# Attention inside tokens: blocks of four tokens as a diagonal left factor, values moved from PSUM

**Profile.** One profiled execution on the slowest core, in us unless ns is written; L12 is line 12 of the kernel. 1 busy time (PEld: TensorE's weight loads), 2 busy tenths in 40 slices (PEclk: granted clock), 3 DMA queues, 4 the chain that ended last, 5 costly groups with the idle time before them and its releaser, 6 DMA issues. The chain is left out here.

```text
span 2603.4 us, 40509 instructions
## 1 busy us (share of the span) xinstructions
PE 2452.1 (94%) x13940; PEld 2051.2 (79%) x13940; DVE 1491.1 (57%) x2998; ACT 1123.7 (43%) x2653; POOL 911.0 (35%) x927
## 2 busy tenths in 40 slices
PE   7999999999999999889999997998899979999977
PEld 6888888888888888668888885786778857888855
DVE  5666666666666666656666665323334454666654
ACT  4444444444444444454455443101025534566532
POOL 6333333333333332144344422223223324455432
PEclk9999999999999999989999998998989989999988
DMA  4111111111111100021111101101830010000001
GB/s 131 39 39 38 38 38 38 38 38 38 38 38 38 38 14 9 28 88 42 41 43 53 40 1 49 49 32 41 163 47 0 0 63 13 16 28 13 1 15 47
DMA packets 82169, 102.04 MB, mean 39 GB/s; under 512 B 8608, under 2 KB 57888, under 8 KB 82080
## 3 DMA queue, kind: packets, MB, share of 16 engines
q1 hardware_dynamic: 82080, 100.86, 13.6%
HBM read 92.45 MB, written 8.39 MB: 39 GB/s over the span
## 5 line engine op out<-in xcount | busy, mean ns | idle before, releaser
L106 PE MATMUL proj<-self_w_lo,self_hT_hi 128*128 128x512 f32 (+1 forms) x1024 | 353.4, 345 | 0.0
L108 PE MATMUL proj<-self_w_hi,self_hT_hi 128*128 128x512 f32 (+1 forms) x1024 | 346.5, 338 | 0.0
L107 PE MATMUL proj<-self_w_hi,self_hT_lo 128*128 128x512 f32 (+1 forms) x1024 | 345.8, 338 | 0.0
L391 POOL TENSOR_TENSOR self_ms<-self_ss,self_epsilon 128x4 f32<-128x4 f32 x128 | 69.1, 540 | 546.9 <-DVE self_ss L464 542.7
L107 PEld LDWEIGHTS proj<-self_w_hi,self_hT_lo 128*128 128x128 f32 x1024 | 195.2, 191 | 24.3
L106 PEld LDWEIGHTS proj<-self_w_lo,self_hT_hi 128*128 128x128 f32 x1024 | 195.0, 190 | 23.9
L108 PEld LDWEIGHTS proj<-self_w_hi,self_hT_hi 128*128 128x128 f32 x1024 | 194.7, 190 | 21.5
L542 ACT ACTIVATE self_sq<-self_tok 128x512 f32<-128x512 f32 x128 | 80.7, 631 | 292.1 <-DVE self_tok L457 292.1
L553 ACT ACTIVATE self_probs<-scores,self_nmax 128x256 f32<-128x256 f32 x256 | 121.6, 475 | 187.2 <-DVE self_nmax L473 187.2
L1521 POOL TENSOR_SCALAR latent_probs<-latent_probs,latent_rsum 128x320 f32<-128x320 f32 x128 | 137.4, 1086 | 170.0 <-DVE latent_rsum L1579 170.0
L603 PE MATMUL scores<-self_kT,self_qT 128*128 128x256 f32 x512 | 150.4, 381 | 3.6 <-ACT self_probs L553 2.8
(11 more groups left out here) (348 smaller groups left out, 6775.5 us busy)
## 6 DMA issues: line engine op xcount, KB each, us to landing
self_raw<-in_L_attn_Wq_dram SPq DMA_DIRECT2D x16, 512.0 KB, 3.9
self_raw<-in_L_attn_Wk_dram SPq DMA_DIRECT2D x16, 512.0 KB, 4.9
self_raw<-in_L_attn_Wv_dram SPq DMA_DIRECT2D x16, 512.0 KB, 6.6
self_raw_o<-in_L_attn_Wo_dram SPq DMA_DIRECT2D x16, 512.0 KB, 7.2
context_raw_q<-in_L_xattn_q_dram SPq DMA_DIRECT2D x8, 1024.0 KB, 5.4
context_raw_o<-in_L_xattn_o_dram SPq DMA_DIRECT2D x8, 1024.0 KB, 5.1
experts_raw<-in_L_experts_dram SPq DMA_DIRECT2D x8, 1024.0 KB, 5.2
latent_raw<-in_L_xattn_q_dram SPq DMA_DIRECT2D x4, 768.0 KB, 4.7
```

What stands on the lines that cost most here:

```text
L106: pe.matmul(out, a_hi, b_lo, start=start, stop=False)
L107: pe.matmul(out, a_lo, b_hi, start=False, stop=False)
L108: return pe.matmul(out, a_hi, b_hi, start=False, stop=stop)
```

**Starting point.**

| | us |
|---|---|
| median of three runs (lowest to highest) | 2607.26 (2604.63 to 2610.79) |
| the profiled execution: its own time | 2605.2 |
| its span in the trace | 2603.4 |
| TensorE busy in the span | 2452.1 (94%) |
| VectorE / ScalarE / GpSimd busy | 1491.1 / 1123.7 / 911.0 |
| mean granted clock of TensorE | 0.969 |

**Computes.**

```python
def _L1_attn_ref(hidden_states, wq, bq, wk, bk, wv, bv, wl, bl):
    H, D = (32, 16)
    q = (hidden_states @ wq.T + bq).reshape(B, S, H, D)
    k = (hidden_states @ wk.T + bk).reshape(B, S, H, D)
    v = (hidden_states @ wv.T + bv).reshape(B, S, H, D)
    scores = jnp.einsum('bshd,bstd->bsht', q, k) / np.sqrt(D).astype(np.float32)
    probs = jax.nn.softmax(scores, axis=-1)
    context = jnp.einsum('bsht,bstd->bshd', probs, v).reshape(B, S, E)
    return context
...
x = x + _L1_attn_ref(_layernorm(x, axis=-1), L1_attn_wq, L1_attn_bq, ...)
```

**Modification.** The tags, the tagged slots, the three cleared spread tiles, the loop of idle products and the probabilities' turn on TensorE go. Only q and k go through DRAM; their spread tiles now hold the two halves of the 256 positions on 64 partitions each, so each spreading DMA is cut in two. The weights of v are reordered on the host by dimension, and ScalarE and VectorE move v from PSUM into a tile by batch and head. The four tokens at one position, one of each batch, make one product: the left factor holds the four batches' queries as diagonal blocks, made by multiplying the spread tile with a column that is one on the batch's own partitions and zero elsewhere (two batches on ScalarE, two on GpSimd); the right factor is the four batches' keys, 32 columns. Values are blocked in the same way on GpSimd. A loop of eight blocks (16 positions of either half) replaces the 64 units; VectorE turns the probabilities in squares of 32x32. The way back takes eight heads at a time.

```diff
-        self.proj = [bank(f"proj{i}") for i in range(RING)]
         several = lambda name, n: ctx.enter_context(nc.psum_tensor(name, [P, n, D], F32))
-        self.scores = several("scores", RING)
+        self.quad = several("quad", 2 * RING)
+        self.proj = [self.quad[:, i, :] for i in range(RING)]
+        self.scores = self.quad[:, RING:2 * RING, :]
...
+    HALF = SEQ // QC
+    ROWS = B * DH
+    WIDE = DH + 1
+    BLOCK = D // H
+    BLOCKS = HALF // BLOCK
     HPC = P // DH
-    LAG, DEEP = 2, 4
-    IDLE_PRODUCTS = 44
     HALVES = T // D
-    BACK = D // P
+    BACK = 8
+    PER_BANK = BACK // RING
+    BACKS = QC * H // BACK
+    ON_ACT = range(0, B // 2)
     FIRST_W = range(2, 2 + KC)
+    V = 2
...
+        own = sb("own", [P, 2, B])
+        nmax = sb("nmax", [P, RING, QC * BLOCK])
+        rsum = sb("rsum", [P, RING, RING, PER_BANK * B])
+        spread = [sb(f"spread_{n}", [P, H, HALF]) for n in "qk"]
+        context = sb("context", [B * WIDE, H, SEQ])
+        values = sb("values", [P, SEQ, WIDE])
+        query_blocks = sb("query_blocks", [P, RING, BLOCK, B, H])
+        value_blocks = sb("value_blocks", [P, RING, QC, BLOCK, B, WIDE])
...
+        shifted = sb("shifted", [P, RING, QC * D])
+        probs = sb("probs", [P, RING, QC * D])
+        probsT = sb("probsT", [P, RING, QC, BLOCK, H])
+        part = shifted[:].rearrange("p r (c n) -> p (r c) n", n=D)[:, 0:RING, :]
+        core.h = stage[:, 0, :].rearrange("p (a d) -> p a d", a=2)
...
+        score_of = lambda m: core.quad[:, m % 2 * QC:(m % 2 + 1) * QC, :]
+        by_token = lambda tile: tile.rearrange("p (n h) -> p n h", h=H)
+        use_of = lambda j, c, i: (j * KC + c) * HALVES + i
+        moves = lambda c, i, dds: [(dd, i * B // HALVES + b, b, c * HPC // 2 + dd) for dd in dds for b in range(B // HALVES)]
+
+        def value_places(c, i, bank, dds):
+
+
+            for dd, batch, b, d in moves(c, i, dds):
+                yield (bank[dd * H:(dd + 1) * H, b * SEQ:(b + 1) * SEQ], bias[dd * H:(dd + 1) * H, V, c:c + 1],
+                       values[batch * H:(batch + 1) * H, :, d])
+
+        def masked(m, b):
+
+
+            return query_blocks[:, m % 2, :, b, :], spread[0][:, :, tokens(m)].rearrange("p h t -> p t h"), \
+                own[:, 0, b:b + 1]
+
+        def back_bank(n):
+            return core.turns[:] if n % 2 == 0 else core.quad[:, 0:RING, :]
...
+                    for s in range(QC):
+                        for b in range(B):
+                            at = s * ROWS + b * DH
+                            sp.dma_start(spread[j][at:at + DH, c * HPC:(c + 1) * HPC, :],
+                                         scratch[j].rearrange("(h d) t -> d h t", d=DH)
+                                         [:, c * HPC:(c + 1) * HPC, b * SEQ + s * HALF:b * SEQ + (s + 1) * HALF])\
+                                .then_inc(spread_loaded[j], 16)
...
-                sp.wait_ge(zeroed, 3)
                 last = None
-                for j in range(3):
+                for j in range(V):
                     for c in range(KC):
...
-                for j in range(3):
-                    pool.memset(spread[j][:], 0.0).then_inc(zeroed, 1)
-                pool.memset(values[:], 0.0).then_inc(zeroed, 1)
-                pool.wait_ge(zeroed, 4)
...
+                pool.memset(values[:, :, DH:WIDE], 1.0).then_inc(ones_ready, 1)
+                pool.wait_ge(consts_loaded, 64)
+
+                def mask_queries(m):
+                    if m == 0:
+                        pool.wait_ge(spread_loaded[0], 16 * B * QC * KC)
+                    if m >= RING:
+                        pool.wait_ge(score_ready, m - 1)
+                    for b in range(B):
+                        if b not in ON_ACT:
+                            out, source, own_rows = masked(m, b)
+                            ins = pool.tensor_scalar(out, source, own_rows, None, ALU.mult)
+                    ins.then_inc(queries_pool, 1)
+
+                def place_values(m):
+                    if m == 0:
+                        pool.wait_ge(ones_ready, 1)
+                        pool.wait_ge(proj_free, use_of(3, 0, 0) + RING)
+                        pool.wait_ge(v_moved, KC * HALVES)
+                    if m >= RING:
+                        pool.wait_ge(out_ready, (m - 1) * QC)
+                    for s in range(QC):
+                        at = s * HALF + m * BLOCK
+                        for b in range(B):
+                            ins = pool.tensor_scalar(value_blocks[:, m % 2, s, :, b, :], values[:, at:at + BLOCK, :],
+                                                     own[:, 1, b:b + 1], None, ALU.mult)
+                        ins.then_inc(values_placed, 1)
+
+                mask_queries(0)
+                mask_queries(1)
+                for m in range(BLOCKS):
+                    place_values(m)
+                    if m + RING < BLOCKS:
+                        mask_queries(m + RING)
...
+                            if j < V:
+                                ins = dve.tensor_scalar(stage[:, c, i * D:(i + 1) * D], bank[:, :], bias[:, j, c:c + 1],
+                                                        scale, ALU.add, ALU.mult)
+                            else:
+                                for source, own_bias, out in value_places(c, i, bank, (2, 3)):
+                                    ins = dve.tensor_scalar(out, source, own_bias, None, ALU.add)
+                            ins.then_inc(proj_free, 1)
+                        if j < V:
...
+                def softmax(m):
+                    r = m % 2
+                    dve.wait_ge(score_ready, m + 1)
+                    scores = score_of(m).rearrange("p s (n h) -> p (s n) h", h=H)
+                    dve.tensor_reduce(nmax[:, r, :], scores, AX.X, ALU.max).then_inc(max_ready, 1)
+                    dve.wait_ge(max_ready, m + 1)
+                    dve.tensor_tensor(by_token(shifted[:, r, :]), scores,
+                                      nmax[:, r, :].unsqueeze(2).broadcast_to([P, QC * BLOCK, H]), ALU.subtract)\
                         .then_inc(shifted_ready, 1)
 
+                def turn(m):
+                    r = m % 2
+                    dve.wait_ge(probs_ready, m + 1)
+                    if m >= RING:
+                        dve.wait_ge(out_ready, (m - 1) * QC)
+                    dve.transpose(probsT[:, r, :, :, :].rearrange("p s n h -> p (s n h)"), probs[:, r, :])\
+                        .then_inc(probsT_ready, 1)
+
+                for m in range(BLOCKS):
+                    softmax(m)
+                    turn(m)
...
+                    for b in ON_ACT:
+                        out, source, own_rows = masked(m, b)
+                        ins = act.activation(out, source, ACT.Copy, scale=own_rows)
+                    ins.then_inc(queries_act, 1)
+
+                for c in range(KC):
+                    for i in range(HALVES):
+                        n = use_of(V, c, i)
+                        act.wait_ge(proj_ready, n + 1)
+                        for source, own_bias, out in value_places(c, i, core.proj[n % 2], (0, 1)):
+                            ins = act.activation(out, source, ACT.Identity, bias=own_bias, scale=1.0)
+                        ins.then_inc(v_moved, 1)
+                    if c in (1, 2):
+                        mask_queries(c - 1)
+
+                def copy_out(m):
+                    for s in range(QC):
+                        act.wait_ge(out_ready, m * QC + s + 1)
+                        at = s * HALF + m * BLOCK
+                        act.copy(context[:, :, at:at + BLOCK].rearrange("p h t -> p t h"),
+                                 by_token(core.outp[s][0:B * WIDE, :])).then_inc(out_copied, 1)
+
+                for m in range(BLOCKS):
+                    act.wait_ge(shifted_ready, m + 1)
+                    act.activation(probs[:, m % 2, :], shifted[:, m % 2, :], ACT.Exp).then_inc(probs_ready, 1)
+                    if m + RING < BLOCKS:
+                        mask_queries(m + RING)
+                    if m:
+                        copy_out(m - 1)
+                copy_out(BLOCKS - 1)
...
+                def scores(m):
+                    if m == 0:
+                        pe.wait_ge(spread_loaded[1], 16 * B * QC * KC)
+                        pe.wait_ge(proj_free, use_of(3, 0, 0) + RING)
+                        pe.wait_ge(v_moved, KC * HALVES)
+                    pe.wait_ge(queries_act, m + 1)
+                    pe.wait_ge(queries_pool, m + 1)
+                    if m >= RING:
+                        pe.wait_ge(shifted_ready, m - 1)
+                    for i in range(BLOCK):
+                        for s in range(QC):
+                            rows = slice(s * ROWS, (s + 1) * ROWS)
+                            last = pe.matmul(score_of(m)[:, s, i * H:(i + 1) * H],
+                                             query_blocks[rows, m % 2, i, :, :].rearrange("p b h -> p (b h)"),
```

(172 more changed lines are left out.)

56 lines of the change are left out of this document (16 added, 40 removed).

**Estimate beforehand.** The prediction took GpSimd to bound the loop, with 91 us replacing some 192; gains of 101 (loop), 7 (projections) and 4 (way back) made 112 us, giving 2,495 us, between 2,462 and 2,545.

**Effect.** The kernel now needs 3.3% less time.

The changed kernel takes 2520.86 us (median of four runs, 2516.72 to 2522.38), 86 us less than before: a ratio of 0.9665, with an interval of 0.9648 to 0.9682. The forecast was 2,495, so 26 us, about a quarter of the expected gain, are missing. The profiled execution has a span of 2517.3 us, and TensorE's mean granted clock fell from 0.969 to 0.945.

The account below looks back on a forecast made before the run.

Parts of the forecast that it names:

- a milder bad case: In the loop, records keep the old cadence: 134 us of loop and about 2,545 us in all; no chance of its own.
- TensorE needs 7.7 us a block, at about 60 ns a record: In each of eight loop blocks, 64 score and 64 weighing records at half the old cadence, an estimate.
- GpSimd takes the path: In the loop, GpSimd's masks and value products bound at 10.4 us a block, 83 us, plus about 8 us: 91 us.
- 192 us between the end of the projections and the last unit: Old kernel's stretch from near 1905 to near 2097 us, to become 91 us, a gain of 101 us.
- The projections lose a wait of 7 us: In the projections, a TensorE hole after the clearing of three large tiles goes, gaining 7 us.
- The way back: After the loop, the return to tokens was to gain some 4 us.
- The strongest case for slower: Loop records at 220 ns, half clock, weight loads exposed, 28 us a block; spreading packets 10 us late: 2,640 us; slower 0.03.

**Why the prediction was right in direction and range, and 26 us too low.**

The kernel takes 2520.86 us where 2,495 was forecast between 2,462 and 2,545. The main cause of the measured gain is the loop: 64 units with about 1,344 records, most of them at 131 ns, 186.2 us in all with a first stretch at half clock and the end, became eight blocks with 1,024 records, 115.6 us. The main cause of what is missing is that TensorE runs these records at half clock, 14.36 us a block, while GpSimd's work, the next limit, is 11.6 us a block. That the range held is partly luck: it reached up to 2,545 us because a milder bad case kept the old 131 ns a record, and the measured 112 ns lie nearer to that case than to the 60 ns of the sum; the clock, the reason for them, had no part in that bound.

- **"TensorE needs 7.7 us a block, at about 60 ns a record" failed.** A block has 128 records. The forecast halved the cadence of the old loop, and so took the old loop's clock along without saying so. The old loop had 128 columns behind each left factor and ran, after its first stretch, at a granted clock of 1.00 (full speed); with 32 columns it is 0.50 for the whole loop, and a score record takes 109 ns, a weighing record 115. That 60 ns was the right price at full clock is seen where the products were made 64 columns wide: 58 and 64 ns at 1.00.
- **"GpSimd takes the path" failed, for the same reason.** Its own price was near: 11.6 us a block in the timeline against 10.4 forecast (in mean spans, a value product 0.974 us against 0.93, a mask 2.04 us against 1.52). But 14.36 us of TensorE lie above it, and GpSimd waits. With products twice as wide the clock rose, GpSimd became the limit, the loop took 87.7 us against 91 forecast, and the kernel 2492.75 us, with more columns to pass, though half of each result then belongs to the wrong position. Even there the agreement is in part luck: eight blocks at 11.6 us would be 92.8 us where 83 were forecast, but the masks of the first two blocks, 8 us, are made ahead of the loop, and GpSimd's unbroken work in it is 84.4 us (1899.38 to 1983.76); 3.3 us follow where 8 were forecast.
- **The clock is lost to the stream itself.** TensorE stood idle for about 4 us ahead of the loop, which looks like the cause. With that hole filled with long products the loop began at 1.00 and fell to 0.50 within five microseconds of unbroken work, and the kernel took 2517.07 us, no change that can be told. The old loop also began at 0.50 behind a hole, and rose to 1.00. What in the new stream costs the clock stays open: 16 products of 128x512 added to each block left it at 0.50.
- **"192 us between the end of the projections and the last unit" was misread.** The projections end near 1894.7 us, not 1905; the ten microseconds of busy TensorE behind them are the 44 idle products, 389 ns each in their own spans. From there to the way back the old kernel spends about 200.8 us, the new one about 119.3: 81.5 us gained against 101 forecast. The two misses partly cancel: the new part is 28 us longer than the 91 forecast, and the old part was 9 us longer than the 192 read.
- **"The projections lose a wait of 7 us" was half right.** The hole near 1853 to 1860 us shrank from 6.78 to 3.24 us; before, the DMA queue had waited 7.8 us for the third tile to be cleared, and after, it has no such wait, but no run restores the clearing alone. Against that the last groups now wait 2.8 us for the values to be moved, by eight operations of some 0.7 us a bank on two engines. Counted from the stage's start, the projections end only 0.2 us earlier.
- **The way back** gave 3.0 us against 4 forecast.
- **The strongest case for slower** had the half clock in it, the thing that did happen, but priced a record at 220 ns, with its weight load exposed, where 109 and 115 were measured. Weight load and columns do not add up in a score record: at half clock it took 109 ns with 64 columns and with 32.

The Trainium skill (TensorE: Matmul & The Clock Gate, in its section on LDWEIGHTS) puts a weight load in nanoseconds at its columns divided by 1.2; an estimate from that is 107 ns for 128 columns and 57 ns for 68. The score record with its 128 columns agrees at half clock, with 109 ns for 32 moving columns and for 64; the weighing record with 68 differs, with 115 ns, and there the measurement decides; at full clock the two take 58 and 64 ns, and for 128 columns that lies well below the estimate.

**What to carry to other kernels.**

A cadence measured in one loop holds at that loop's granted clock alone; before it is scaled to smaller products, ask whether the new stream will be granted the same clock, and price the loop at either level. A TensorE that is busy all the time can be at half speed, and then the engine that a forecast at full clock names as the limit only waits. Fewer columns behind the same left factor need not be cheaper: a score record took 109 ns at half clock with 64 columns and with 32, and with 32 the full clock was not held, so that the trial with 64 was 28 us faster, though half of its results belong to the wrong position.

**What the runs showed of the hardware that was not expected.**

- A loop in which TensorE was busy without a break ran at 0.50 for 115 us with float32 products of 32 columns; with 64 columns, in a trial in which two products write the same place, the clock was back at 1.00 some 20 us after the loop began, and fell once more, to a mean of 0.71 over ten microseconds, after TensorE had waited for GpSimd.
- Sixteen single-pass products of 128x512 in each block, between the short ones, did not raise the clock, and each cost about 0.66 us. In a row of 28, at full clock, they took 0.23 us each (6.51 us). What makes them so dear between short products was not tried.
- Twice the moving columns cost a score record nothing at half clock: 109 ns with 32 columns and with 64. For the weighing record it was not read, as the clock rose while the first ones ran.
- GpSimd's product with a per-partition factor took 2.04 us for 128x512 read across tokens, against 1.52 us for the tagged fill of the same size.
